# Token mixer as four skewed chains of blocks, with parts of the VectorE work on ScalarE and GpSimd

**Trace summary.** How to read it: one execution, slowest core, us unless ns; L and a number is a source line. 1 busy time by engine, 2 the same in 40 slices (tenths; PEclk the granted TensorE clock), 3 DMA queues, 4 the chain that set the end, 5 groups by cost and what they waited for, 6 DMA issues and landing times. The chain is left out here.

```text
span 3497.9 us, 59508 instructions
## 1 busy us (share of the span) xinstructions
PE 3074.4 (88%) x14262; PEld 2213.8 (63%) x14262; DVE 2647.1 (76%) x5066; ACT 1914.2 (55%) x3559; POOL 2058.1 (59%) x2617
## 2 busy tenths in 40 slices
PE   6889989989679999999999999999989999688297
PEld 4666666766446666666666666666666666466176
DVE  6988888888677777787787777778778778465654
ACT  4444444444256666666667667666666666300164
POOL 3545456444437777777677777777777767500154
PEclk9999999999789999999999999999999999899599
DMA  3000000000100000000000000000000000333144
GB/s 121 25 7 25 1 19 13 7 7 0 59 8 11 11 11 10 13 9 11 11 11 14 9 9 15 9 10 13 9 12 13 9 10 9 105 127 115 57 117 95
DMA packets 70839, 100.36 MB, mean 29 GB/s; under 512 B 16224, under 2 KB 48224, under 8 KB 70240
## 3 DMA queue, kind: packets, MB, share of 16 engines
q1 hardware_dynamic: 52320, 74.24, 7.1%
q0 software_dynamic: 7680, 12.72, 1.8%
q10 hardware_dynamic: 10496, 9.51, 0.8%
HBM read 62.50 MB, written 33.95 MB: 28 GB/s over the span
## 5 line engine op out<-in xcount | busy, mean ns | idle before, releaser
L1195 ACT ACTIVATE at_e<-at_ps_s 128x512 f32<-128x512 f32 (+3 forms) x1280 | 672.6, 530 | 413.5 <-PE at_ps_s L1301 390.8
L1089 POOL TENSOR_TENSOR at_e_lo<-at_e,at_e_hi 128x512 fp32r<-128x512 f32 x512 | 694.7, 1364 | 254.2 <-ACT at_e_hi L1199 207.2
L1265 DVE TENSOR_REDUCE at_part_max<-at_ps_max 128x1 f32<-128x512 f32 x768 | 519.9, 684 | 143.4 <-PE at_ps_max L1373 137.8
L1373 PE MATMUL at_ps_max<-at_k_hh,at_q_hl 128*128 128x512 f32 (+3 forms) x1280 | 503.2, 409 | 75.1 <-DVE at_k_lo L1246 43.3
L1280 DVE TENSOR_TENSOR at_e_lo<-at_e,at_e_hi 128x512 fp32r<-128x512 f32 (+3 forms) x768 | 511.1, 666 | 72.7 <-POOL at_e_hi L1106 69.1
L1106 POOL TENSOR_SCALAR at_e_hi<-at_e 128x512 fp32r<-128x512 f32 (+3 forms) x768 | 477.1, 621 | 145.5 <-POOL at_e L1102 97.3
L1300 PE MATMUL at_ps_s<-at_q_hl,at_k_hh 128*128 128x512 f32 (+3 forms) x1280 | 479.0, 374 | 40.0 <-ACT at_e_hi L1199 21.7
L1312 PE MATMUL at_ps_o<-at_e_hi,at_v_lo 128*66 128x512 f32 (+3 forms) x1280 | 474.3, 371 | 0.8 <-POOL at_e_hi L1106 0.8
L1315 PE MATMUL at_ps_o<-at_e_lo,at_v_hi 128*66 128x512 f32 (+3 forms) x1280 | 464.9, 363 | 10.2 <-DVE at_e_lo L1280 8.9
L1301 PE MATMUL at_ps_s<-at_q_hm,at_k_lo 128*128 128x512 f32 (+3 forms) x1280 | 470.3, 367 | 0.0
L1313 PE MATMUL at_ps_o<-at_e_hi,at_v_hi 128*66 128x512 f32 (+3 forms) x1280 | 462.2, 361 | 0.0
(11 more groups left out here) (247 smaller groups left out, 5863.8 us busy)
## 6 DMA issues: line engine op xcount, KB each, us to landing
attention_t<-at_o_sb SPq DMA_DIRECT2D x128, 128.0 KB
ro_o_slab<-attention_t SPq DMA_DIRECT2D x8, 2048.0 KB, 11.0
ex_w_up<-in_w_up SPq DMA_DIRECT2D x8, 768.0 KB, 4.0
ex_w_dn<-in_w_dn SPq DMA_DIRECT2D x8, 768.0 KB, 5.9
tm_done<-in_w_in SPq DMA_DIRECT2D x8, 512.0 KB, 5.2
h_mixed<-tm_done SPq DMA_DIRECT2D x8, 512.0 KB, 2.8
la_rows<-h_mixed SPq DMA_DIRECT2D x8, 512.0 KB, 4.6
ro_rows<-h_mixed SPq DMA_DIRECT2D x8, 512.0 KB, 5.2
```

Source lines behind the costliest of these rows:

```text
L1089: pool.tensor_tensor(e_lo[sn % E_RING][:, off:], e[sn % E_RING][:, off:], e_hi[sn % E_RING][:, off:].bitcast(F32), ALU.subtract).then_inc( ...
L1195: act.activation(e[sn % E_RING][:, off:], ps_s[sn % S_RING][:, off:], ACT.Exp, scale=SCALE).then_inc(e_ready.sem, 1)
L1265: dve.tensor_reduce(part_max[:, i, u:u + 1], ps_max[n % MAX_RING][:, 0:w], AX.X, ALU.max).then_inc(max_read.sem, 1)
L1373: pe.matmul(ps_max[n % MAX_RING][:, 0:w], q_hl[hn][:, i * P:(i + 1) * P], k_hh[hn][:, u * QB:u * QB + w], start=True, stop=True).then_inc( ...
```

**Old kernel.**

- time, median of 3 runs: 3501.14 us (3500.02 to 3504.99)
- the profiled execution's own time: 3499.62 us
- its span, first to last instruction: 3497.9 us
- mean granted TensorE clock: 0.962
- busy: PE, DVE, ACT, POOL: 3074.4, 2647.1, 1914.2, 2058.1 us
- mixer: first and last scan begin at: 42.0 and 903.7 us

**Computes.**

```python
x = tok_emb[tokens] + pos_emb[jnp.arange(tokens.shape[1])][None]
for l in range(L):                      # L = 4, D = 256, INNER = 512, N = 64; x is (2, 2048, D)
    xp = x @ W_in[l].T
    x_in, x_gate = jnp.split(xp, 2, axis=-1)
    xc = causal depthwise convolution of x_in, 4 taps, + conv_b[l]
    u = _silu(xc)
    Bu = u @ W_B[l].T
    h_t = 0.95 * h_(t-1) + 0.05 * Bu_t  # scan over the 2048 positions
    y = (hs @ W_C[l].T + D_vec[l] * u) * _silu(x_gate)
    z = y @ W_out[l].T + x
    x = (z - mean(z)) * rsqrt(var(z) + 1e-5) * ln_g[l] + ln_b[l]
h = x
h = h + attention(layernorm(h))
h = h + routed_experts(layernorm(h))
```

**Modification.** The units no longer run round by round. Each sequence's four blocks are put on two streams (even and odd blocks), which gives four chains; the streams are skewed, so that the next unit's input was, but for the very first and the very last steps, normalised three units earlier and not in the present unit. Such an input is turned and split early in the unit (after the inner half); otherwise late, as before. All 32 units are written out instead of a loop. The factor 0.05 is multiplied into the state weights once, and the scan reads the matmul's bank directly. ScalarE takes over the copies of the convolution's halo, the rounding of the state and the normalisation of the rows, as scale and shift; GpSimd computes the shift, and does the gate products ahead of the scaled rows. Embedded rows are gathered straight into the residual, four gathers for each unit, and the positions are added in one operation.

The diff, cut to its core (indices that only change their form are left out):

```diff
+    STREAMS = 2
+    CHAINS = STREAMS * B
...
+    steps = sorted(((l, blk) for blk in range(BLOCKS) for l in range(L)),
+                   key=lambda s: 2 * (s[0] + L * (s[1] // STREAMS)) + 3 * (s[1] % STREAMS))
+    PLACES = [(l, b, blk) for l, blk in steps for b in range(B)]
+    UNITS = len(PLACES)
+    UNIT_OF = {p: u for u, p in enumerate(PLACES)}
+    FIRST_OF = [UNIT_OF[l, 0, 0] for l in range(L)]
...
+    def source(t):
+        l, b, blk = PLACES[t]
+        return UNIT_OF[l - 1, b, blk] if l > 0 else None
+    def chain(u):
+        return PLACES[u][2] % STREAMS * B + PLACES[u][1]
+    def turns_late(u):
+        return u + 1 < UNITS and source(u + 1) == u + 1 - B
+    def turns_early(u):
+        return u + 1 < UNITS and not turns_late(u)
+    fills = [("turn", 0, k) for k in range(KC)]
+    for u in range(UNITS):
+        turned = [("turn", u + 1, k) for k in range(KC)]
+        fills += [("inner", u, c) for c in range(IC)] + turned * turns_early(u)
+        fills += [("gate", u, c) for c in range(IC)] + turned * turns_late(u)
+    fill_no = {f: n for n, f in enumerate(fills)}
...
+                pool.tensor_scalar(w_b[:, l], w_b[:, l], INP, 1.0, ALU.mult, ALU.mult).then_inc(w_b_scaled, 1)
...
+            def scale_of(u):
+                pool.wait_ge(stat_step.sem, stat_step.at((u + 1) * STAT_PER))
+                pool.wait_ge(z_hat_ready.sem, z_hat_ready.at(u * TB))
                 pool.tensor_tensor(rstd[:], var_eps[:], minus_half[:], ALU.pow).then_inc(rstd_ready.sem, 1)
-                rows = resid[b] if l < L - 1 else done[b]
+                pool.wait_ge(rstd_ready.sem, rstd_ready.at(u + 1))
+                pool.tensor_tensor(shift[:], minus_mean[:], rstd[:], ALU.mult).then_inc(shift_ready.sem, 1)
...
+            for u in range(UNITS):
+                if u >= 1:
+                    scale_of(u - 1)
                 y = act_u[u % 2]
                 for c in range(IC):
-                    pool.wait_ge(c_drained.sem, c_drained.at(rnd, u * C_PER + c + 2))
-                    pool.wait_ge(a_drained.sem, a_drained.at(rnd, u * A_PER + GATES + c + 1))
+                    pool.wait_ge(c_drained.sem, c_drained.at(u * C_PER + c + 2))
+                    pool.wait_ge(a_drained.sem, a_drained.at(fill_no["gate", u, c] + 1))
                     pool.tensor_tensor(y[:, c, :], y[:, c, :], gate[:, c, :],
                                        ALU.mult).then_inc(y_ready.sem, 1)
-                if u == 1 and not last:
-                    pool.wait_ge(emb_added.sem, emb_added.at(rnd, 2))
-                    gather(rnd + 1)
-            run(pool, unit, norm_rows)
+                if u >= 1:
+                    norm_rows(u - 1)
+                for b in range(B):
+                    for blk in range(STREAMS, BLOCKS):
+                        if u == UNIT_OF[L - 1, b, blk - STREAMS] + 1:
+                            pool.wait_ge(d_drained.sem, d_drained.at(u * D_PER))
+                            gather(UNIT_OF[0, b, blk])
+            scale_of(UNITS - 1)
+            norm_rows(UNITS - 1)
...
+            def normalise(u):
+                act.wait_ge(rows_ready.sem, rows_ready.at((u - 1) * TB))
+                if u >= 2 and PLACES[u - 2][0] < L - 1:
+                    l, b, blk = PLACES[u - 2]
+                    act.wait_ge(a_full.sem, a_full.at(fill_no["turn", UNIT_OF[l + 1, b, blk], KC - 1] + 1))
+                act.wait_ge(shift_ready.sem, shift_ready.at(u + 1))
+                for t in range(TB):
+                    act.activation(z_hat[u % 2][:, t, :], z[:, t, :], ACT.Identity, scale=rstd[:, t:t + 1],
+                                   bias=shift[:, t:t + 1]).then_inc(z_hat_ready.sem, 1)
...
+                act.activation(xin[:, :, 0:HALO], tail, ACT.Copy).then_inc(halo_in.sem, 1)
...
+                act.activation(tail, xin[:, :, BLK:], ACT.Copy).then_inc(tail_kept.sem, 1)
+                if turns_early(u):
+                    take_inputs(u + 1)
...
                 for c in range(IC):
-                    take(rnd, n + GATES + c, gate[:, c, :], ACT.Silu)
-                if u == UNITS - 1 and last:
-                    return
-                if u == 0 or u == UNITS - 1:
-                    take_inputs(rnd, u)
-                else:
-                    pl = (u - 1) // B
-                    take_inputs(rnd, u, ACT.Identity,
-                                lambda k: dict(scale=g_col[:, pl, k:k + 1], bias=b_col[:, pl, k:k + 1]))
-                if first and u % B == 0 and l + 1 < L:
-                    round_weights(l + 1)
+                    if c == 3 and u >= 1:
+                        normalise(u - 1)
+                    if c == 1:
+                        act.wait_ge(c_full.sem, c_full.at(u * C_PER))
+                        act.wait_ge(c_drained.sem, c_drained.at(u * C_PER + 1))
+                        act.activation(hs_split[:], hs, ACT.Copy).then_inc(h_rounded.sem, 1)
+                    take(fill_no["gate", u, c], gate[:, c, :], ACT.Silu)
+                if turns_late(u):
+                    take_inputs(u + 1)
...
-                dve.tensor_copy(xin[:, :, 0:HALO], conv_tail[:, u]).then_inc(halo_in.sem, 1)
...
-                dve.tensor_copy(conv_tail[:, u], xin[:, :, BLK:]).then_inc(tail_kept.sem, 1)
...
-                dve.tensor_scalar(hs[:], ring_c[n % C_RING][:], INP, None, ALU.mult).then_inc(c_drained.sem, 1)
-                dve.wait_ge(c_drained.sem, c_drained.at(rnd, n + 1))
-                dve.tensor_tensor_scan(hs[:], decay[:], hs[:], state_tail[:, u:u + 1], ALU.mult,
-                                       ALU.add).then_inc(scanned.sem, 1)
-                dve.wait_ge(scanned.sem, scanned.at(rnd, u + 1))
-                dve.tensor_copy(hs_split[:], hs[:]).then_inc(h_split.sem, 1)
...
+                dve.tensor_tensor_scan(hs, decay[:].broadcast_to([P, BLK]), ring_c[n % C_RING][:], state, ALU.mult,
+                                       ALU.add).then_inc(c_drained.sem, 1)
...
+            def split_state(u):
+                state = state_tail[:, PLACES[u][0] * B + PLACES[u][1]:][:, 0:1]
+                dve.wait_ge(h_rounded.sem, h_rounded.at(u + 1))
                 dve.tensor_tensor(hs_split[N:], hs[N:], hs_split[N:].bitcast(F32),
                                   ALU.subtract).then_inc(h_split.sem, 1)
-                dve.tensor_copy(state_tail[:, u:u + 1], hs[:, BLK - 1:])
-            def row_stats(rnd, u):
-                b = place(u)[1]
+                dve.tensor_copy(state, hs[:, BLK - 1:]).then_inc(state_kept.sem, 1)
...
-            def normalise(rnd, u):
-                dve.wait_ge(rows_ready.sem, rows_ready.at(rnd, u * TB))
-                if place(u - 1)[0] < L - 1:
-                    dve.wait_ge(a_full.sem, a_full.at(rnd, (u + 1) * A_PER))
-                dve.wait_ge(rstd_ready.sem, rstd_ready.at(rnd, u + 1))
-                for t in range(TB):
-                    dve.tensor_scalar(z_hat[:, t, :], z[:, t, :], mean_var[:, t, 0:1], rstd[:, t:t + 1],
-                                      ALU.subtract, ALU.mult).then_inc(z_hat_ready.sem, 1)
+                dve.tensor_scalar(minus_mean[:], mean_var[:, :, 0], -1.0, None, ALU.mult).then_inc(stat_step.sem, 1)
...
-            def unit(rnd, u, first, last):
-                convolve(rnd, u)
-                if first and u == 0:
+            def unit(u):
+                convolve(u)
+                if turns_early(u):
+                    split_inputs(u + 1)
+                if u == 0:
                     split_w_c()
-                if u >= 1 or not first:
-                    row_stats(rnd, u - 1)
-                recur(rnd, u)
-                if u == 0:
-                    embed(rnd, 1)
-                if u == UNITS - 1 and not last:
-                    embed(rnd + 1, 0)
-                if u >= 1 or not first:
-                    normalise(rnd, u - 1)
-                add_skip(rnd, u, range(0, IC // 2))
-                if u < UNITS - 1 or not last:
-                    split_inputs(rnd, u)
-                add_skip(rnd, u, range(IC // 2, IC))
-                if first and u % B == 0 and u // B + 1 < L:
-                    split_weights(u // B + 1)
-            def finish(rnd, u):
-                row_stats(rnd, u)
-                normalise(rnd, u)
+                if u >= 1:
+                    row_stats(u - 1)
+                recur(u)
+                split_state(u)
+                add_skip(u, range(0, IC // 2))
+                if turns_late(u):
+                    split_inputs(u + 1)
+                add_skip(u, range(IC // 2, IC))
+                for m in range(1, L):
+                    if u == FIRST_OF[m] - B:
+                        split_weights(m)
+                for b in range(B):
+                    for blk in range(1, BLOCKS):
+                        if u == UNIT_OF[0, b, blk] - 2:
+                            embed(u + 2)
...
+            def turn(t):
+                w = source(t)
+                if w is None:
+                    _, b, blk = PLACES[t]
```

(153 more changed lines are left out.)

242 lines of the change are left out of this document (130 added, 112 removed).

**Predicted.** The prediction took TensorE's own order to bound the mixer: 27 intervals at 25.3 us and four at 28.5 make 797 instead of 862, a gain of 65 less about 10, so 55 us and 3447 us, range 3425 to 3480.

**Outcome.** Change in run time: -1.2%.

| | before | after |
|---|---|---|
| time, median | 3500.58 us (4 runs) | 3457.96 us (4 runs, 3457.63 to 3468.89) |
| profiled execution: own time, span | 3499.62, 3497.9 us | 3457.91, 3456.2 us |
| first scan, last scan begin | 42.0, 903.7 us | 46.3, 875.1 us |
| one unit, most scan-to-scan intervals | 27.2 us | 25.8 us |

The ratio of after to before is 0.9883 (95% interval 0.9862 to 0.9904): 1.2% faster.

What follows compares the result with a forecast made beforehand.

Steps and rivals of the forecast that it cites:

- The sum's time for a unit: Mixer, scan to scan: 27 intervals at 25.3 us each, TensorE's matmuls plus short stalls for two banks.
- its price for the late units: Mixer: four late intervals at 28.5 us each, within 797 us for all intervals instead of 862.
- its deduction for start and end: About 10 us off the gain for scaled state weights, fuller front gathers, first-round weights and the longer last normalisation.
- The waits that the skew removes: Mixer: TensorE's waits for split input (1.3 us a unit) and normalised rows (0.6) vanish in 28 of 32 units.
- VectorE "can no longer hold TensorE up": Mixer: VectorE loses normalisation, halo copy, state scaling and rounding, falling from 24.6 to about 20.5 us a unit.
- TensorE's own order: Mixer: the limit that remains, matmuls plus short stalls for the state projection's two banks, 25.3 us a unit.
- the forecast's 55 us: Whole kernel: predicted net gain, 65 us from the mixer's intervals less about 10 us for start and last normalisation.
- The strongest way to the other side: Mixer: ScalarE's program order delays units 2.5 us beyond TensorE's slack, 28.0 us a unit, kernel about 3510; slower given 0.06.
- VectorE's relief: Mixer: normalisation, halo copy and state scaling leave VectorE, 31.2 + 14.6 + 9.6 us in 14 units, 4.0 us each.

**Why the prediction was right, and which of its steps missed.**

The forecast was 3447 us, faster, with 3425 to 3480 as the range; the kernel took 3458 us. Direction and range held. The sum's time for a unit, its price for the late units and its deduction for start and end did not.

**The main cause.** A unit of the mixer is a closed loop through TensorE and VectorE, and the change shortens it from 27.2 to 25.8 us in the steady units: TensorE no longer waits 1.3 us for the split input and 0.2 to 0.5 us for the normalised rows of its own unit, and a wait of 0.8 us for the convolution is new. Neither half of the change does that by itself. With the skewed order alone, and the work back on VectorE and in GpSimd's old order, a unit took 27.0 us and the kernel 3490 us (ratio 0.9964 to before). With the moved work alone, in the old order, a unit took 30.5 us and the kernel 3557 us (1.0151). Together they gave 0.9883. The old order makes each unit wait for its own normalisation, which on ScalarE stands behind gates and a shift and so comes later; about 1 us of those 30.5 was not waiting but slower matmuls, at a granted clock of 0.95 in the mixer instead of 0.99. The skew removes that wait, but with VectorE as full as before the same unit waits for VectorE's next step instead (1.6 us a unit in the back-projection) and for GpSimd's gate products, which came behind the row products (0.8 us). With the skew and only the normalisation moved, and GpSimd's new order, a unit took 26.35 us; with everything but the normalisation moved, 26.3. GpSimd's order was not changed by itself, so its own part is not known.

**The waits that the skew removes.** The prediction took the wait for the split input (1.3 us a unit) and that for the normalised rows (0.6) away in 28 of 32 units. That holds: both groups show 0.0 us of idle time after in the early-turned units of the stretch 300 to 700 us. (Of the 17.6 us that it read as the wait for the split input, the row puts only 7.6 down to the split and 9.9 to "issue"; the trace before has the latter at the same place in the unit, 1.05 to 1.32 us each.) But what they were worth was not their sum of 1.9 us; with the skew alone only 0.2 us a unit was gained.

**The step that failed: VectorE "can no longer hold TensorE up".** It was forecast to fall from 24.6 to about 20.5 us a unit and leave TensorE's own order as the limit, at 25.3. Measured, VectorE is busy 171.72 of 200 us, 22.1 us of a unit of 25.8, and the chain through it still sets the unit: TensorE waits 0.8 us in each projection to the state (11.9 us in 15 units) for the convolution. The 20.5 us took VectorE's operations over at their old durations. GpSimd now does the row products behind the gate products, and there they run beside the convolution: a tap takes 1.10 us or more beside them and 0.74 to 0.75 alone, and the convolution grew from 10.25 to 12.84 us. The term of the sum that this made too small is the 25.3 us a unit. With GpSimd's row operations cut to 8 columns of 256 (the rest of the rows left out) the convolution took 9.76 us, the wait was 0.0, the unit 24.9 us and the kernel 3421 us. So TensorE's own limit is 24.9, a little under the forecast's 25.3, and the collision keeps the unit 0.9 us above it.

A row product shows the same from the other side: 782 ns before, where it ran beside other work of VectorE, and 1191 ns after. The Trainium skill, in "SBUF — State Buffer", section "SBUF: two separate sides", says that VectorE and GpSimd share a pair of ports as an exclusive lock, held for a whole instruction, and counts a VectorE operation with two SBUF inputs among those that take it. This trace agrees that they collide: skip additions, which read one operand from PSUM, keep 0.70 us each beside GpSimd's gate products (two in 1.41 us), while taps, with both in SBUF, slow down from 0.75 to 1.10 us or more. The size is less than whole-instruction exclusion would give: an estimate by that rule is 0.75 for a tap and 0.70 for a row product with VectorE idle (four in 2.82 us at the mixer's end), 1.45 us a pair, and the taps beside row operations alone took 1.10 to 1.22.

**The late units and the start.** The sum had 27 intervals at 25.3 and four at 28.5, 797 us; measured were 828.8. About 13 us of the 32 missing are 27 units at 25.8. The four late intervals took 123.2 us instead of 114: 30.2 and 32.3 near the start, 30.2 and 30.4 at the end. In the two near the start TensorE waited 1.29 us each for the normalised rows and 2.40 and 2.24 us ahead of the next inner half, and the second of them ran at a granted clock of 0.89. The remaining 10 us lie for the most part in early units that took longer than the steady ones: 27.9, 28.5 and 28.3 us for three, 26.5 for four. With the moved work in the old order, where nearly every unit is late, a unit cost the same 30.5 us.

**What made up for it.** The sum took off 10 us for start and end. The start did cost 4.3 us (first scan at 46.3 instead of 42.0), but from the last scan to the first transpose of the latent stage it took 41.6 us instead of 46.6. Behind that, code that the change does not touch took 2539.5 us instead of 2547.6. So the forecast's 55 us (65 less 10) stands against a measured 32.9 in the intervals, 0.8 at start and end, and 8.0 behind the mixer, 41.7 us of span. The 8.0 us are no part of what was forecast, and each of the two figures is from one execution, while 17 executions of the kernel before, timed together, lay between 3495.1 and 3509.2 us; so a part of the agreement is luck.

**The strongest way to the other side** that the prediction named was ScalarE's program order holding each unit up by more than TensorE's slack. In the skewed order it did not: the back-projection follows the gates and waits for the split state 0.2 us a unit in the mean, 0.5 at most. In the old order the normalisation, behind three gates on ScalarE, did hold each unit up, and the kernel was slower than before.

**Left open.** Of the 8 us behind the mixer, 7.3 lie in the attention (1974.8 us from its first to its last score maximum instead of 1982.1), about 1 us at each turn of its loop. Writing out the old kernel's rounds did not bring them (2547.5 us behind the mixer), but within that one execution turns of 252.0 to 252.5 us were followed by turns of 250.7 and 250.8; the other kernels built from the changed one showed 2536.3 to 2546.0 us there. What sets it was not found, and it is not shown that the change does. Whether another order of GpSimd's products keeps the gain and avoids the collision was not tried. The run with short row operations also removed GpSimd's own time, and its taps still met the short operations, so the 37 us by which it lay below the change are not the price of the collision alone.

**What to carry to other kernels.**

When a unit of a software pipeline is a loop through several engines, write the loop down with its parts and ask what each edit does to the loop; a wait that is removed is worth only the distance to the next longest way round, and two edits that are worth little or harm alone can be worth much together. When work moves to another engine or another place in the order, price anew not only it but whatever it now runs beside: here the convolution, which the change did not touch, grew by 2.6 us a unit.

**What the runs showed of the hardware.**

- A `scalar_tensor_tensor` of 128x512 from SBUF took 0.74 to 0.75 us alone, 1.10 to 1.22 us while GpSimd worked on 128x256 rows, and 1.64 to 1.75 us beside GpSimd's products of 128x512 (in the kernel with the skew alone); a group of four `tensor_scalar` of 128x256 took 1.38 us with GpSimd idle and 2.21 us beside its row products, though each reads one tensor only.
- The small halo copy (128x12) on VectorE before took 0.16 to 0.17 us when no gate product of GpSimd ran, and 1.16 to 1.20 us beside one, as in 22 of 32 units; its mean of 1.04 us in the stretch 500 to 900 us, which the prediction counted as VectorE's relief, is for the most part this collision. On ScalarE the copy took 0.21 us.
- GpSimd's row operations on 8 columns took 0.20 to 0.21 us with VectorE idle and about 0.65 us beside a tap; on 256 columns they took 0.70 us with VectorE idle.
- With waits of 1.29 and 2.25 us in each unit (the moved work in the old order), TensorE's granted clock over the mixer was 0.95, with stretches at 0.50 (1.2 GHz) behind such waits; with steady units that wait 0.8 us at one place and 0.4 at another it was 0.99.
